# A state-space scan's input product du*B: from VectorE's multiply with spread rows to TensorE matmuls against diagonals of B

## The chip, the cores and the metric

One Trainium2 chip, all 8 cores, one program. Each core works on its own four of the 32 sequences (256 tokens of 128 features) and there is no traffic between cores. The metric is the device time in microseconds of the slowest core. Engine names in the profile: PE is TensorE (PEld its weight loads), DVE is VectorE, ACT is ScalarE, POOL is GpSimd, SP is SyncE.

## The reference

A two-layer decoder: layer 0 is a Mamba block, cross attention with 8 head pairs, and a mixture of 8 experts; layer 1 is self attention, cross attention and a second mixture of experts. Only the Mamba block is touched. Cut to what matters:

```python
x_dbl = u @ x_proj_w
delta, b, c = jnp.split(x_dbl, [D_INNER, D_INNER + D_STATE], axis=-1)
delta = jax.nn.softplus(delta @ dt_proj_w + dt_proj_b)
a = -jnp.exp(A_log)                               # 256 channels, 16 states

def step(h, inp):
    u_t, d_t, b_t, c_t = inp
    h = jnp.exp(d_t[:, :, None] * a) * h + d_t[:, :, None] * b_t[:, None, :] * u_t[:, :, None]
    y_t = jnp.einsum('bds,bs->bd', h, c_t)
    return (h, y_t)
```

The term `d_t * u_t * b_t` (the kernel's `du` times B, for each channel, state and token) is what is computed in another way.

## The kernel before

Each core's 256 tokens are two **streams** t = 0 and 1 of 128 tokens (two sequences of 64). Both go through the same list of steps (`program`, L168), and every engine alternates between the streams by a hand-written table, `TURNS` (L186): so many steps of stream 0, so many of stream 1, and so on. Each engine executes its queue strictly in that order; semaphores tie the engines together. PSUM is split into four banks for each stream (`at(t, i)`).

The scan of a stream runs in 8 steps s of two states each (`PAIR`, `STEPS`). The 256 channels lie on the 128 partitions in two halves, so a step works on 128 x (2 states x 2 halves x 128 tokens) = 128x512 values:

- `spread` (PE, L559): for every second step, eight small bf16 matmuls copy four rows of B into bank 3 and four rows of C into bank 1, on all 128 partitions. B and C are first split into three bf16 parts (`bc_split`, DVE L1008 to L1012).
- `decay` (ACT, L798): four exponentials. `copy_c` (ACT, L827): the C rows from PSUM to SBUF, every second step.
- `scan` (DVE): the product of `du` with the B rows into bank 2 (L991), and then the recurrence (L999) from the decay and bank 2 into `state` (in the tile `swept`).
- `weigh` (POOL, L927): state times C. For stream 1 in all but the last step POOL also adds the two states (L930).
- `add` (PE): matmuls with the identity that sum the weighed states into y in bank 0: two of 128x256 in a step, and one where POOL has added them.

Ahead of a stream's scan stands `steps` (delta, du, B and C; `late` holds delta and du); after it `gate_y` and `mix` (DVE L1051 to L1060) form the output and the next norm. Stream 0's scan runs first, beside the keys and values of the cross attention (`keys0`, `values_c`); stream 1's scan runs beside stream 0's cross attention (`queries0`, `scores0`, softmax, `probs`, `values0`, `out0`). Behind both stands stream 0's first mixture of experts. `WARM` (L208) puts matmuls without use ahead of some PE steps.

A float32 matmul appears as two PE records in the trace, and a bf16 one as one.

## Time and profile before

| | us |
|---|---|
| runs (median of 3) | 170.93 (170.84 to 171.66) |
| the profiled execution | 170.61 |
| its span, slowest core (7) | 168.9 |
| spans of the 8 cores | 164.7 to 168.9 |
| busy, core 7: PE / PEld | 147.4 / 117.3 |
| busy, core 7: DVE / ACT / POOL | 122.5 / 75.5 / 41.0 |

All times of single instructions are of core 7, in us from the start of its span; 1.7 us of the execution lie outside the span. Busy time of PE counts a matmul from its start to the end of its pass through the array, so records overlap, and the spacing of starts tells what the queue can take. The granted TensorE clock of core 7 reads 1.00 in every stage.

### The profile page before, as it was taken

The numbers are of one execution on the slowest core, as the hardware profiler recorded it, in microseconds if no ns is written. First come the engines' busy times: TensorE is split into PE (matmuls) and PEld (weight loads), VectorE is DVE, ScalarE is ACT, GpSimd is POOL, SyncE is SP. The second block draws the span as 40 slices with busy tenths as digits, with TensorE's granted clock in tenths as the row PEclk, the third lists the DMA queues.
The fourth block names the chain that finished last, engine by engine and source line by source line (L and its number), as shares of the span: only waits on it lengthen the run. The fifth ranks groups of instructions, "written<-read, shape, count | busy, mean of one in ns | idle before, by whom it ended". The sixth has DMA issues, their size and how long they took to land.

```text
span 168.9 us, 3586 instructions; the slowest of 8 cores (164.7 to 168.9 us)
## 1 busy us (share of the span) xinstructions
PE 147.4 (87%) x1368; PEld 117.3 (69%) x1368; DVE 122.5 (73%) x337; ACT 75.5 (45%) x202; POOL 41.0 (24%) x59
## 2 busy tenths in 40 slices
PE   7799669968798868999998799898799899889994
PEld 2387535856385556799987299685469779788993
DVE  0444799887999997599977998886795765545852
ACT  3135795945984890144251072351147135342310
POOL 5200066551497399200205000201200200100000
PEclk9999999999999999999999999999999999999999
DMA  3998999996000000000000000000000000000001
GB/s 118 238 288 238 332 327 349 379 306 276 8 4 0 4 2 0 0 4 0 0 6 0 4 0 0 4 2 0 4 2 0 4 0 0 0 4 0 0 0 35
DMA packets 2195, 12.40 MB, mean 73 GB/s; under 512 B 377, under 2 KB 1026, under 8 KB 1666
## 3 DMA queue, kind: packets, MB, share of 16 engines
q1 hardware_dynamic: 1744, 11.71, 22.0%
q10 hardware_dynamic: 434, 0.47, 0.8%
q8 instruction: 11, 0.18, 0.4%
q14 instruction: 6, 0.05, 0.1%
...
## 4 chain that ended last, share of the span: by engine, by line
PE 29%; issue 22%; DVE 7%; POOL 6%; POOLq 0%; ACT 0%; DVEq 0%
PE ps L452 27%; POOL swept L927 3%; POOL swept L930 1%; PE ps L625 1%; DVE xn L982 1%; POOL rstd L908 1%; PE ps L466 1%; DVE swept L999 1%; DVE late L1093 1%; DVE x_res L1186 1%; DVE stats L975 1%; POOL x_res L916 0%; DVE gated L1157 0%; DVE Kx L1036 0%; DVE row_sum L1072 0%
## 5 line engine op out<-in xcount | busy, mean ns | idle before, releaser
L452 PE MATMUL ps<-xT,pack_moe 128*128 128x128 f32 x256 | 34.7, 279 | 0.4 <-ACT xT L776 0.4
L452 PEld LDWEIGHTS ps<-xT,pack_moe 128*128 128x128 f32 x256 | 31.1, 192 | 2.4 <-issue 2.1
L927 POOL TENSOR_TENSOR swept<-swept,c_copy 128x512 f32<-128x512 f32 x16 | 20.3, 1271 | 27.4 <-DVE swept L999 24.9
L908 POOL TENSOR_TENSOR rstd<-var_eps,half 128x1 f32<-128x1 f32 x12 | 6.6, 549 | 66.6 <-DVE var_eps L977 66.6
L798 ACT ACTIVATE decay<-late,pack_mamba 128x128 f32<-128x128 f32 x64 | 20.3, 395 | 2.3 <-DVE late L1022 2.3
L999 DVE TENSOR_TENSOR_SCAN swept<-decay,ps 128x512 f32<-128x512 f32 x16 | 19.5, 1220 | 2.1 <-ACT decay L798 0.5
L452 PE MATMUL ps<-swept,ident 128*128 128x256 f32 x50 | 14.5, 404 | 4.2 <-POOL swept L930 2.2
L1186 DVE SCALAR_TENSOR_TENSOR x_res<-ps,gate,x_res 128x128 f32<-128x128 f32 x32 | 11.2, 349 | 9.6 <-PE ps L452 8.6
L776 ACT COPY xT<-ps 128x128 f32<-128x128 f32 x12 | 3.2, 265 | 25.4 <-PE ps L466 25.3
L452 PEld LDWEIGHTS ps<-swept,ident 128*128 128x128 f32 x50 | 8.4, 189 | 8.7 <-POOL swept L927 4.7
L452 PE MATMUL ps<-pack_moe,pack_front 128*128 128x128 f32 x96 | 14.1, 283 | 0.2
L452 PE MATMUL ps<-pack_moe,swept 128*128 128x128 f32 x96 | 13.8, 280 | 0.1
L452 PEld LDWEIGHTS ps<-pack_moe,pack_front 128*128 128x128 f32 x96 | 12.0, 191 | 1.1 <-issue 0.7
L452 PEld LDWEIGHTS ps<-pack_moe,swept 128*128 128x128 f32 x96 | 12.0, 191 | 0.7 <-issue 0.5
L991 DVE TENSOR_TENSOR ps<-late,ps 128x512 f32<-128x512 f32 x16 | 11.1, 694 | 1.4 <-PE ps L452 0.7
L452 PE MATMUL ps<-warm 128*128 128x512 bf16 x34 | 10.6, 447 | 1.2 <-DVE warm L1195 1.2
L836 ACT ACTIVATE scores<-scores 128x512 f32<-128x512 f32 x12 | 7.5, 631 | 9.4 <-DVE scores L1067 4.8
L867 ACT ACTIVATE gated<-ps 128x256 f32<-128x256 f32 x16 | 6.1, 384 | 9.8 <-PE ps L452 9.8
L840 ACT COPY probsT<-ps 128x512 f32<-128x512 f32 x12 | 6.9, 586 | 2.9 <-PE ps L625 2.8
L872 ACT ACTIVATE swept<-ps,pack_moe 128x128 f32<-128x128 f32 x16 | 4.6, 367 | 7.1 <-PE ps L452 7.1
L452 PE MATMUL ps<-bc_split,sel 96*128 96x128 bf16 x64 | 4.9, 219 | 2.9 <-DVE ps L991 2.5
L452 PEld LDWEIGHTS ps<-warm 128*128 128x128 bf16 x34 | 3.3, 109 | 5.5 <-issue 2.5
...
## 6 DMA issues: line engine op xcount, KB each, us to landing
...
pack_shape<-in_shape SPq DMA_DIRECT2D x1, 326.0 KB, 13.9
```

The lines of the kernel that those rows point to most:

```text
L452: return pe.matmul(out_ap, lhsT, rhs, start=start, stop=stop)
L776: act.copy(xT[:, cols(t)], at(t, norm_bank(l), P)).then_inc(xT_ready[t], 1)
L798: ins = act.activation(decay[:, s % RING, i, c, :], delta[:, c, cols(t)], ACT.Exp, scale=a_neg[:, c, n:n + 1])
L836: act.activation(rows_of(t, j), rows_of(t, j), ACT.Exp).then_inc(exp_done[t], 1)
L840: act.copy(probsT[:, t, j * HP // 2:(j + 1) * HP // 2].rearrange("p h q -> p (h q)"), at(t, probs_bank(k) + j)).then_inc(pT_ready[t], 1)
L867: act.activation(gated[:, t, e % RING, :], at(t, e % RING, C0 * P), ACT.Tanh, scale=0.5).then_inc(tanh_done[t], 1)
L872: ins = act.activation(hidden[t][:, e % RING, c, :], at(t, bank_slot(m, e) % RING)[:, c * P:(c + 1) * P], ACT.Relu, bias=b_1[:, e, c:c + 1])
L908: pool.tensor_tensor(rstd[:, t:t + 1], var_eps[:, t:t + 1], half[:, t:t + 1], ALU.pow).then_inc(rstd_ready[t], 1)
L927: pool.tensor_tensor(weighed[:, s % RING], state[:, s % RING], c_rows, ALU.mult).then_inc(hc_done[t], 1)
L991: dve.tensor_tensor(at(t, 2).rearrange("p (i c t) -> p i c t", i=PAIR, c=NC), du[:, :, cols(t)].unsqueeze(1).to_broadcast([P, PAIR, NC, P] ...
L999: dve.tensor_tensor_scan(state[:, s % RING].rearrange("p i c t -> p (i c t)"), decay[:, s % RING].rearrange("p i c t -> p (i c t)"), at(t, 2),
L1186: dve.scalar_tensor_tensor(x_res[:, t, :], at(t, 3, D), gate[:, t, e:e + 1], x_res[:, t, :], ALU.mult, ALU.add).then_inc(acc_done[t], 1)
```

## The change

1. **The product goes to PE.** `du` is transposed on PE (`turn_du`) and copied to SBUF by DVE (`duT`: tokens on partitions). `step_inputs` also computes B with tokens on partitions (two matmuls of 128x16), which DVE copies to `b_tok`. For every second step DVE makes four diagonal matrices (`diagonal`: identity times a column of `b_tok`, 128x512, both inputs in SBUF). `feed` multiplies `duT` by two of them: two float32 matmuls of 128x256 for a scan step, into banks 3 and 2 in turn, so that a step's product can be made while the step before is scanned. The scan reads its bank. DVE's product L991 is gone, and so are the B rows of `spread`.
2. **Fewer pair sums on POOL.** POOL adds the two states of stream 1 in steps 0 to 4 only (`SUMMED` = 5); in steps 5 and 6 PE sums both, as it did in step 7.
3. **Queues.** New `TURNS` for four engines, and four of the seven `WARM` entries are gone (15 matmuls of 128x512, bf16).

```diff
 def scan(t):
-    steps = [("spread", t, 0)]
+    steps = [("turn_du", t), ("spread", t, 0), ("feed", t, 0), ("feed", t, 1)]
     for s in range(STEPS):
         steps += [("decay", t, s)]
         if s % 2 == 0:
             steps.append(("copy_c", t, s // 2))
             if s // 2 + 1 < STEPS // 2:
                 steps.append(("spread", t, s // 2 + 1))
-        steps += [("scan", t, s), ("weigh", t, s)]
+        steps.append(("scan", t, s))
+        if s % 2 == 0 and s // 2 + 1 < STEPS // 2:
+            steps.append(("diagonal", t, s // 2 + 1))
+        if s + 2 < STEPS:
+            steps.append(("feed", t, s + 2))
+        steps.append(("weigh", t, s))
...
 WARM = {
-    ("norm", 0, 1): 4,
-    ("norm", 0, 2): 4,
-    ("probs", 0, 0, 0): 2,
-    ("queries0", 0, 0): 5,
...
                 for c in range(NC):
-                    ins = mm(bc, w_xbc[:, c, :], u_act[:, c, cols(t)], c == 0, c == NC - 1)
+                    mm(bc, w_xbc[:, c, :], u_act[:, c, cols(t)], c == 0, c == NC - 1)
+                for c in range(NC):
+                    ins = mm(b_bank(t), u_act[:, c, cols(t)], w_xbc[:, c, 0:N], c == 0, c == NC - 1)
...
+            def turn_du(t):
+                pe.wait_ge(fed[t], 3)
+                for c in range(NC):
+                    ins = pe.transpose(at(t, 0)[:, c * P:(c + 1) * P], du[:, c, cols(t)], ident)
+                ins.then_inc(duT_done[t], 1)
+
+            def feed(t, s):
+
+                if s == 0:
+                    pe.wait_ge(fed[t], 4)
+                if s % 2 == 0:
+                    pe.wait_ge(fed[t], diagonal_fed(s // 2))
+                if s >= 2:
+                    pe.wait_ge(scan_done[t], s - 1)
+                b_diagonal = diagonals(t, s // 2)[:, s % 2 * PAIR:(s % 2 + 1) * PAIR]
+                for c in range(NC):
+                    ins = mm(bu_bank(t, s).rearrange("p (i c t) -> p c i t", i=PAIR, c=NC)[:, c], duT[t][:, c * P:(c + 1) * P], b_diagonal)
+                ins.then_inc(bu_done[t], 1)
...
-                if t == 1 and s < STEPS - 1:
+                if t == 1 and s < SUMMED:
                     pool.wait_ge(hc_done[t], weighed_by(t, s))
                     pool.tensor_tensor(weighed[:, s % RING, 0], weighed[:, s % RING, 0], weighed[:, s % RING, 1], ALU.add).then_inc(hc_done[t], 1)
...
-                b_rows = at(t, 3)[:, s % 2 * PAIR * P:(s % 2 + 1) * PAIR * P].rearrange("p (i t) -> p i t", i=PAIR)
-                dve.tensor_tensor(at(t, 2).rearrange("p (i c t) -> p i c t", i=PAIR, c=NC), du[:, :, cols(t)].unsqueeze(1).to_broadcast([P, PAIR, NC, P]),
-                                  b_rows.unsqueeze(2).to_broadcast([P, PAIR, NC, P]), ALU.mult).then_inc(bu_done[t], 1)
...
+                dve.wait_ge(duT_done[t], 1)
+                dve.tensor_copy(duT[t], at(t, 0, NC * P)).then_inc(fed[t], 1)
+
+            def diagonal(t, g):
+                if g >= 2:
+                    dve.wait_ge(bu_done[t], 2 * (g - 1))
+                dve.tensor_tensor(diagonals(t, g), ident.unsqueeze(1).to_broadcast([P, GROUP, P]),
+                                  b_tok[t][:, g * GROUP:(g + 1) * GROUP].unsqueeze(2).to_broadcast([P, GROUP, P]), ALU.mult).then_inc(fed[t], 1)
```

DVE's queue from stream 0's `steps` into its scan. Before:

```order
L1012 TENSOR_TENSOR bc_split<-bc_res,bc_mid 32x128
L1015 TENSOR_SCALAR y_sum<-u_act,pack_mamba 128x256 x2
L1017 TENSOR_SCALAR pack_mamba<-a_exp 128x32
L1020 SCALAR_TENSOR_TENSOR late<-ps,early 128x2x128
L1021 TENSOR_TENSOR late<-late,u_act 128x2x128
L1022 MEMSET late 128x2x2
L991 TENSOR_TENSOR ps<-late,ps 128x512
L999 SCALAR_TENSOR_TENSOR swept<-decay,ps 128x512
```

And now (`scores<-ident,probsT` is a set of diagonals, `probsT<-ps` the copies of B and of du transposed):

```order
L1041 TENSOR_TENSOR bc_split<-bc_res,bc_mid 32x128
L1060 TENSOR_TENSOR scores<-ident,probsT 128x512
L1045 TENSOR_SCALAR y_sum<-u_act,pack_mamba 128x256 x2
L1047 TENSOR_SCALAR pack_mamba<-a_exp 128x32
L1050 SCALAR_TENSOR_TENSOR late<-ps,early 128x2x128
L1051 TENSOR_TENSOR late<-late,u_act 128x2x128
L1053 MEMSET late 128x2x2
L1055 COPY probsT<-ps 128x256
L1027 SCALAR_TENSOR_TENSOR swept<-decay,ps 128x512
L1060 TENSOR_TENSOR scores<-ident,probsT 128x512
L1027 SCALAR_TENSOR_TENSOR swept<-decay,ps 128x512 x2
```

The first diagonals stand ahead of delta and du, the products are gone, and a set of diagonals follows every second scan.

PE's queue from the sixth step of stream 0's scan to stream 1's first B and C rows. Before (`swept,ident` are the additions to y, `bc_split,sel` the spread rows, `early`, `u_act` and the first `pack_mamba` stream 1's `steps`, `ctxT,pack_keys` stream 0's keys):

```order
L452 MATMUL ps<-swept,ident 128x256 x2
L452 MATMUL ps<-early 128x128 x2
L452 MATMUL ps<-u_act,early 128x128 x4
L452 MATMUL ps<-u_act,pack_mamba 96x128 x2
L452 MATMUL ps<-bc_split,sel 128x128 x8
L452 MATMUL ps<-swept,ident 128x256 x6
L452 MATMUL ps<-ctxT,pack_keys 128x128 x8
L452 MATMUL ps<-swept,ident 128x256 x2
L452 MATMUL ps<-bc_split,sel 128x128 x8
```

And now (`scores,probsT` is a feed, `ident,late` the transposition of du):

```order
L473 MATMUL ps<-bc_split,sel 128x128 x4
L473 MATMUL ps<-scores,probsT 128x2x128 x2
L473 MATMUL ps<-swept,ident 128x256 x2
L473 MATMUL ps<-scores,probsT 128x2x128 x2
L473 MATMUL ps<-early 128x128 x2
L473 MATMUL ps<-u_act,early 128x128 x4
L473 MATMUL ps<-u_act,pack_mamba 96x128 x2
L473 MATMUL ps<-pack_mamba,u_act 128x16 x2
L473 MATMUL ps<-swept,ident 128x256 x4
L473 MATMUL ps<-ctxT,pack_keys 128x128 x8
L585 MATMUL ps<-ident,late 128x128 x2
L473 MATMUL ps<-swept,ident 128x256 x2
```

Stream 1's `steps` stood ahead of three and a half scan steps' work of stream 0; now they stand behind the last feed. The transposition of stream 1's du, which waits for DVE, stands ahead of stream 0's last addition.

DVE's queue where stream 1's scan begins, before:

```order
L977 TENSOR_SCALAR var_eps<-mean_var 128x1
L991 TENSOR_TENSOR ps<-late,ps 128x512
L999 SCALAR_TENSOR_TENSOR swept<-decay,ps 128x512
L982 TENSOR_SCALAR xn<-x_mix,mean_var,rstd 128x128
L991 TENSOR_TENSOR ps<-late,ps 128x512
```

And now:

```order
L1012 TENSOR_SCALAR var_eps<-mean_var 128x1
L1027 SCALAR_TENSOR_TENSOR swept<-decay,ps 128x512
L1017 TENSOR_SCALAR xn<-x_mix,mean_var,rstd 128x128
L1060 TENSOR_TENSOR scores<-ident,probsT 128x512
```

The second set of stream 1's diagonals follows stream 0's `xn` directly.

## Rows read from the trace of the kernel before

**Rows 1.** Busy time in five stretches: us, busy (records) by engine, clock, DMA.

```profile
19.80:37.40 17.60, 14.14 (x86) 9.94 (x84) 15.74 (x19) 13.96 (x42) 8.88 (x7) 1.00 1.01 342
37.40:43.70 6.30, 4.85 (x35) 3.45 (x33) 5.25 (x16) 3.85 (x11) 1.81 (x2) 1.00 0.54 211
43.70:57.20 13.50, 12.39 (x128) 8.62 (x128) 12.77 (x19) 10.06 (x27) 9.42 (x10) 1.00 0.00 1
57.20:68.10 10.90, 8.28 (x112) 6.16 (x112) 9.25 (x16) 6.15 (x15) 8.69 (x9) 1.00 0.01 2
68.10:168.90 100.80, 91.99 (x953) 78.59 (x953) 71.64 (x242) 33.68 (x94) 8.60 (x15) 1.00 0.01 3
```

**Rows 2.** The page's costliest groups: busy, mean ns, idle before and its releaser.

```profile
L927 POOL TENSOR_TENSOR swept<-swept,c_copy 128x512 f32<-128x512 f32 x16 | 20.3, 1271 | 27.4 <-DVE swept L999 24.9
L798 ACT ACTIVATE decay<-late,pack_mamba 128x128 f32<-128x128 f32 x64 | 20.3, 395 | 2.3 <-DVE late L1022 2.3
L999 DVE TENSOR_TENSOR_SCAN swept<-decay,ps 128x512 f32<-128x512 f32 x16 | 19.5, 1220 | 2.1 <-ACT decay L798 0.5
L991 DVE TENSOR_TENSOR ps<-late,ps 128x512 f32<-128x512 f32 x16 | 11.1, 694 | 1.4 <-PE ps L452 0.7
```

**Rows 3.** Timeline, start of stream 0's scan: start, us, what, idle before.

```profile
16.87 0.28 DVE L1012 TENSOR_TENSOR bc_split<-bc_res,bc_mid 32x128 bf16<-32x128 f32 x1
...
18.09 0.42 DVE L1020 SCALAR_TENSOR_TENSOR late<-ps,early 128x256 f32<-128x256 f32 x1 [0.20 <-ACT early L810]
18.41 1.13 PE L452 MATMUL ps<-ctxT,pack_keys 128*128 128x128 f32 x8 [1.46 <-issue]
18.55 0.43 DVE L1021 TENSOR_TENSOR late<-late,u_act 128x256 f32<-128x256 f32 x1
...
19.14 0.98 ACT L798 ACTIVATE decay<-late,pack_mamba 128x128 f32<-128x128 f32 x3 [0.82 <-DVE late L1022]
...
20.54 1.22 DVE L999 TENSOR_TENSOR_SCAN swept<-decay,ps 128x512 f32<-128x512 f32 x1
```

**Rows 4.** Timeline, stream 1's steps and what follows them on PE.

```profile
30.30 0.71 PE L452 MATMUL ps<-early 1*128 1x128 f32 x4
...
32.37 0.61 PE L452 MATMUL ps<-bc_split,sel 96*128 96x128 bf16 x8
...
32.82 1.08 PE L452 MATMUL ps<-swept,ident 128*128 128x256 f32 x4
...
34.22 1.13 PE L452 MATMUL ps<-swept,ident 128*128 128x256 f32 x4 [0.32 <-POOL swept L927]
...
36.15 1.22 DVE L999 TENSOR_TENSOR_SCAN swept<-decay,ps 128x512 f32<-128x512 f32 x1 [0.50 <-DVE ps L991]
...
37.29 1.95 PE L452 MATMUL ps<-ctxT,pack_keys 128*128 128x128 f32 x16
...
39.07 1.03 PE L452 MATMUL ps<-swept,ident 128*128 128x256 f32 x4
```

**Rows 5.** Timeline, VectorE and GpSimd side by side at three places.

```profile
37.45 1.27 POOL L927 TENSOR_TENSOR swept<-swept,c_copy 128x512 f32<-128x512 f32 x1 [1.19 <-DVE swept L999]
...
37.91 0.89 DVE L1010 CAST bc_split<-bc_res 32x128 bf16<-32x128 f32 x1
...
44.90 0.32 DVE L982 TENSOR_SCALAR xn<-x_mix,mean_var,rstd 128x128 f32<-128x128 f32 x1
...
45.06 1.29 POOL L927 TENSOR_TENSOR swept<-swept,c_copy 128x512 f32<-128x512 f32 x1 [1.37 <-DVE swept L999]
...
54.89 1.04 POOL L936 TENSOR_TENSOR scores<-scores,row_sum 128x512 f32<-128x512 f32 x1
...
55.57 0.91 DVE L1078 TENSOR_TENSOR scores<-scores,row_sum 128x512 f32<-128x512 f32 x1
```

**Rows 6.** Timeline, stream 0's output and the start of stream 1's scan.

```profile
39.84 0.43 DVE L1021 TENSOR_TENSOR late<-late,u_act 128x256 f32<-128x256 f32 x1
...
42.05 0.29 DVE L1060 TENSOR_TENSOR x_mix<-x_in,ps 128x128 f32<-128x128 f32 x1 [0.66 <-PE ps L452]
...
43.76 1.22 DVE L999 TENSOR_TENSOR_SCAN swept<-decay,ps 128x512 f32<-128x512 f32 x1
...
46.34 1.24 PE L452 MATMUL ps<-warm 128*128 128x512 bf16 x5
...
47.42 1.95 PE L452 MATMUL ps<-xT,pack_attn 128*128 128x128 f32 x16
```

**Rows 7.** Timeline, softmax of stream 0 and the scan step after it.

```profile
51.21 0.67 DVE L1064 TENSOR_REDUCE row_max<-ps 128x8 f32<-128x512 f32 x1
...
57.18 1.22 DVE L999 TENSOR_TENSOR_SCAN swept<-decay,ps 128x512 f32<-128x512 f32 x1
```

**Rows 8.** The chain that ended last, from stream 1's scan to the experts.

```profile
57.18 1.23 DVE swept L999
...
58.48 1.27 POOL swept L927
...
59.83 0.72 POOL swept L930
...
64.71 1.24 POOL swept L927
65.95 0.04 issue
65.99 1.15 PE ps L452 x4
67.14 0.02 issue
67.16 0.43 DVE y_sum L1051
...
68.35 0.33 PE ps L466
```

**Rows 9.** Durations of single additions to y: ns min/median/max, starts, shape.

```profile
L452 PE MATMUL ps<-swept,ident x5: 379/379/382, 36.6 to 39.3; 128*128 128x256 f32 x5
```

**Rows 10.** Timeline of PE where stream 0's experts begin.

```profile
68.52 0.62 PE L452 MATMUL ps<-pack_shape,y_sum 128*128 128x128 f32 x4
69.08 1.13 PE L452 MATMUL ps<-xT,pack_moe 128*128 128x128 f32 x8
```

More of the change, by code:

```diff
@@ L48 @@
 STEPS = N // PAIR
+SUMMED = 5
 RING = 3
@@ L396, in cols, with diagonals, b_bank, diagonal_fed @@
             return slice(t * P, (t + 1) * P)
+        duT = [probsT[:, t].rearrange("p h q -> p (h q)")[:, 0:NC * P] for t in range(STREAMS)]
+        b_tok = [probsT[:, t].rearrange("p h q -> p (h q)")[:, NC * P:NC * P + N] for t in range(STREAMS)]
+        GROUP = 2 * PAIR
+        def diagonals(t, g):
+            return scores[:, t, g % 2 * GROUP * P:(g % 2 + 1) * GROUP * P].rearrange("p (i t) -> p i t", i=GROUP)
+        def b_bank(t):
+            return ps[:, 2, P:P + N] if t == 0 else ps[:, 7, 3 * P:3 * P + N]
+        def diagonal_fed(g):
+            return 2 if g == 0 else 4 + g
+        def bu_bank(t, s):
+            return at(t, 3 - s % 2)
         def norm_bank(l):
@@ L410, in weighed_by @@
         def weighed_by(t, s):
-            return s + 1 if t == 0 else 2 * s + 1
+            return s + 1 + (0 if t == 0 else min(s, SUMMED))
         def summed_by(t, s):
-            return s + 1 if t == 0 else min(2 * s + 2, 2 * STEPS - 1)
+            return s + 1 + (0 if t == 0 else min(s + 1, SUMMED))
         def pairs(j):
@@ L580, in add_states @@
                 pe.wait_ge(hc_done[t], summed_by(t, s))
-                pieces = PAIR if t == 0 or s == STEPS - 1 else 1
+                pieces = PAIR if t == 0 or s >= SUMMED else 1
                 for i in range(pieces):
@@ L766, in _ @@
             fill(bank(5), WARM_CONV)
-            run("tensor", {"keep_warm": keep_warm, "steps": steps_of, "spread": spread, "add": add_states, "keys0": keys0, "values_c": values_of_context, "context": context, "gate_y": gate_y, "norm": norm, "queries0": queries0,
+            run("tensor", {"keep_warm": keep_warm, "steps": steps_of, "turn_du": turn_du, "feed": feed, "spread": spread, "add": add_states, "keys0": keys0, "values_c": values_of_context, "context": context, "gate_y": gate_y, "norm": norm, "queries0": queries0,
                  "scores0": scores0, "probs": probs, "values0": values0, "out0": out0, "project1": project1, "queries_x": queries_x,
@@ L1007, in steps_of @@
                 c = cols(t)
+                dve.tensor_copy(b_tok[t], b_bank(t))
                 link(dve.tensor_copy(bc_split[:, c], bc))
@@ L1214, in _ @@
             dve.wait_ge(u_ready, NC)
-            run("vector", {"steps": steps_of, "scan": scan_step, "masks": masks, "context": context, "gate_y": gate_y, "mix": mix, "stats": stats_of, "norm": norm, "max0": max0,
+            run("vector", {"steps": steps_of, "scan": scan_step, "diagonal": diagonal, "masks": masks, "context": context, "gate_y": gate_y, "mix": mix, "stats": stats_of, "norm": norm, "max0": max0,
                  "shift0": shift0, "sum0": sum0, "out0": out0, "rotate": rotate, "max1": max1, "scale_out": scale_out, "out1": out1,
```

39 lines of the change are left out of this document (16 added, 23 removed), and 11 rows, old and new, of the table TURNS.

## The prediction, made before the changed kernel ran

> **What bounds the kernel now.** Read first the busy time by stretches [rows 1]. Up to 68.1 us the two scans run, and DVE is the fullest engine of three of the four stretches: 15.74 of 17.60 us in stream 0's scan, 12.77 of 13.50 in the first half of stream 1's. PE shows 14.14, 4.85, 12.39 and 8.28 us, in sum 39.7 of 48.3, so 8.6 us of it are idle. Behind 68.1 us PE is busy for 92.0 of 100.8 us, and the changed queue is nearly the same there. So the question is when PE reaches stream 0's experts: at 69.08 us now [rows 10]. What the scans save or lose up to there I pass on to the end one for one.
>
> Next, the groups [rows 2]: a scan step costs DVE a product of 0.69 and a recurrence of 1.22, about 2.0 us with the gaps, ACT four exponentials in 1.3 (three of them take 0.98 [rows 3]), POOL 1.27, and for stream 1 another 0.72. Last, the chain [rows 8]: at the end of stream 1's scan it runs through POOL, 1.27 + 0.72 + gaps = 2.05 us a step, then PE's last addition, DVE's gating and the norm.
>
> **What the change takes off.** DVE loses 16 products of 0.69: 11.1 us. It gains 8 sets of diagonals of the same 128x512 shape (0.69 each while nothing holds them up, 5.5), two copies of 128x256 from PSUM (about 0.42, as L1020's 128x256 takes [rows 3]) and two tiny ones (some 0.2): 1.2. Net −4.4 us on DVE. POOL loses two pair sums, −1.5 us. On their own these two would shorten the stretch.
>
> **What it puts on PE.** One float32 matmul of 128x256 is two records. Four of them span 1.03 us when they start behind other work, and one lasts 0.38, so starts are (1.03 − 0.38)/3 = 0.217 us apart [rows 4, 9]: one `feed`, four records, holds the queue for 0.87 us, like one addition to y; started after a wait it takes 1.13 to the end. Added: 16 feeds, 13.9; two transpositions of du, four records of 128 columns each, 0.111 apart (16 take 1.78 us, 37.29 to 39.07 [rows 4]), 0.55 each with the start, 1.1; B by tokens, 8 records, at most 0.9 at the same spacing, since its weights are as large (nothing shows a 16-column matmul behind full weights; the lower bound is 0.3, by its columns); two more additions in steps 5 and 6, 0.9. Sum 16.8. Removed: B rows, half of 0.45 us (32.37 to 32.82 [rows 4]) eight times, 1.8, and 15 warming matmuls, five of them 1.24 [rows 6], 3.7. **Net +11.3 us of work against 8.6 us of idle time**: PE is overfull by 2.7 us before a single wait is counted. Part of the busy time is the tail of a matmul (0.38 − 0.22) ahead of a wait, some 20 times, 3 us, that could be filled; so the bare sum allows −0.5 to +2.7. PE becomes the bound of the scans; what decides is how the queue falls. I carry it on through five points.
>
> *1. Start of stream 0's scan.* DVE copies B (0.2) and makes the first diagonals (0.69) ahead of delta, which started only 0.20 us after its own release: everything from delta on moves by 0.83, du ends at 19.81 instead of 18.98 [rows 3]. Then, on PE: transpositions to 20.4; stream 1's second keys, 0.9, to 21.3; C rows 0.22; the feed begins at 21.5 and ends at 22.6. First recurrence 22.6 instead of 20.54: **2.1 late**.
>
> *2. Stream 0's scan.* Two feeds, C rows and two value matmuls (4 records of 512, 0.43 each by the same rate) bring PE to 25.2. From there 6 feeds, 5 additions and two sets of C rows, 11 x 0.87 + 0.44 = 10.0: last feed issued 35.25, last recurrence 35.5 to 36.7; before, it was 36.15 to 37.37 [rows 4]. PE's period is 1.85 us a step, against DVE's 2.0 before: the scan itself **wins back 2.8**.
>
> *3. What stood under it.* Stream 1's `steps` took PE from 30.30 to 32.37, hidden beside DVE [rows 4]. They now follow the last feed: 35.25 + 2.07 + 0.45 = 37.8. Abs on ACT (0.4), then DVE: copy 0.2, the splitting 1.41 (as at the start), diagonals 0.69, delta and du 0.9: du is there at 41.6, against 40.27 [rows 6]. Its transposition stands ahead of stream 0's last addition: that ends at 42.15 + 0.87 + 0.17 = 43.2, against 40.10 [rows 4]. `x_mix` 45.1 (was 42.05), stream 1's first recurrence 46.05 (was 43.76 [rows 6]): **2.3 late**. This is the place where the gain of point 2 is lost.
>
> *4. A port.* [Rows 5] show what diagonals of two SBUF inputs can meet. The cast L1010 began while POOL's multiply ran from 37.45 to 38.72 and took 0.89, to 38.80 (it takes 0.22 otherwise: at 16.39 its start and the next op's are 0.22 apart, and the splitting ends at 17.15 [rows 3]); L1078, with two SBUF inputs as the diagonals have, began under a POOL operation that ended at 55.93 and itself ended 0.55 us later, 0.91 instead of 0.69. The product that is removed had one input in PSUM, and ran beside POOL at 0.69 all along. So an operation of this kind that begins second waits for POOL to finish. The Trainium skill says the same of this pair (SBUF — State Buffer, "SBUF: two separate sides"): the shared ports are an exclusive lock, and the later of the two is blocked for the whole instruction. By that rule, which the trace agrees with, a DVE operation that begins first is not slowed; without it the diagonals would cost 0.69 everywhere and the next sentence's term would be nought. Stream 1's second set comes behind `xn`, 0.4 us after the recurrence, and POOL's weighing starts 0.08 after it: the set ends at 47.27 + 0.08 + 1.27 + 0.55 = 49.17 instead of 48.3. It gates feed 2, in front of the queries on PE: 50.1 against 47.42, **2.7 late**. The other sets follow a recurrence directly (0.04 us, POOL 0.08), and I take DVE as first, as `xn` at 44.90 was ahead of POOL at 45.06 and kept its 0.32 [rows 5]; POOL is then held 0.6, which its own slack on PE's queue covers in stream 0's scan (0.2 to 0.4 us spare).
>
> *5. Softmax and the end.* The row maximum starts at 53.5 (51.9 + 1.39 for the scores), was 51.21. From it to the recurrence took 5.97 us [rows 7]; now one recurrence lies inside (+1.26) and the product is gone (−0.77): next recurrence 60.0 against 57.18, **2.8 late**. Diagonals to 61.9, weighing 61.9 to 63.2, pair sum 63.9, addition 64.4, feed 7 to 65.3, then on PE `out0` and the context keys, 1.8 + 0.7 (were in POOL's shadow), additions 5 and 6, 1.7, and 7, 0.9: y is complete at 70.5, against 67.14 [rows 8]: 3.4 late. Behind it 1.94 us passed to the experts' start [rows 8, 10], with the norm's transposition after the gating; now it stands ahead, 1.5: PE starts the experts at 72.05 instead of 69.08. **+3.0 us.**
>
> Against the profiled execution (170.61, of which the span is 168.9): 173.6. That execution is 0.3 below the median of the runs, 170.93; as a median I say **173.9**. The removed warming costs nothing: it stood where the feeds now keep PE busy, and the granted clock reads 1.00 throughout [rows 1].
>
> **Rivals.**
> - *PE packs tighter (faster side).* The same work without idle time: the lower end of the bare sum, −0.5, less 0.6 if B by tokens costs 0.3. DVE is relieved by 4.4 and POOL by 1.5, so nothing else need be late. It decides where PE's idle time between 20 and 70 us falls under 1 us. Against it: each of points 1, 3 and 5 holds a stretch in which PE waits for a serial chain through DVE and ACT (0.4, 0.4 and 1 us), and the first feed 2 in stream 1 as well. 169.8 to 170.4.
> - *In between, no change that shows:* the chains of points 4 and 5 give way (scores ready while DVE has time, out0 in PE's gaps) and only point 3's 2.3 or less stays, partly made good by POOL's 1.5: 170.4 to 171.8.
> - *POOL gets the ports first.* The 0.04 us between the two starts is less than anything in [rows 5]. Then each set behind a recurrence lasts 1.27 + 0.55 instead of 0.69, +1.2. DVE then needs 2 x 1.26 + 1.9 = 4.4 us for two steps, more than PE's 3.7, and passes it: three sets in stream 0's scan cost 3 x 0.7 = 2.1, the last set of stream 1 another 1.3. +3.4: 177.3.
>
> **Chances.** My reading, 172 to 175.3: 0.5. POOL first (175.3 to 178): 0.18. No change: 0.17. PE tight: 0.15. Under 0.5% (0.85 us) a measurement of this kernel can hardly be told from no change. Faster 0.15, same 0.17, slower 0.68. The range leaves out the outer part of both ends: 170.1 to 177.
>
> **What would show it.** In the changed profile: first recurrence near 22.6 and the last of stream 0 near 36.7; recurrences 1.85 us apart with idle time on DVE released by PE; stream 1's `steps` on PE after 35; 0.69 or 1.8 us for a set of diagonals tells point 4 from the third rival; the first expert matmul near 72. I am wrong if PE shows idle time of several us in the scans (then a feed is cheaper than 0.87), or if the experts start late and the end does not follow.

## The result, and the profile after

| | before | after |
|---|---|---|
| runs, us | 170.92 (170.84 to 171.66) | 174.85 (174.59 to 176.51) |
| ratio, 95% interval | | 1.0254 [1.0204, 1.0303] |
| profiled execution, its span | 170.61, 168.9 (core 7) | 174.59, 172.9 (core 0) |
| busy PE / DVE / ACT / POOL | 147.4 / 122.5 / 75.5 / 41.0 | 158.1 / 119.2 / 75.0 / 41.6 |

Some executions of every kernel here are disturbed for a long part on one die; times and counts of runs below leave those out.

The change made the kernel 2.5% slower; 173.9 was forecast. To see where, cut each core's time at marks that both traces have: the first matmul that makes B and C (14.63 us on core 7 before, 14.31 on core 0 after), single recurrences (numbered 0 to 7 in stream 0 and in stream 1), and the first expert matmul:

| stretch | before | after | |
|---|---|---|---|
| first B and C matmul to the first recurrence | 5.90 | 7.29 | +1.39 |
| stream 0's first to last recurrence | 15.62 | 13.33 | −2.29 |
| to stream 1's first | 7.61 | 10.07 | +2.46 |
| to stream 1's fifth | 13.42 | 14.24 | +0.82 |
| to stream 1's last | 6.19 | 5.44 | −0.75 |
| to the experts | 5.71 | 6.67 | +0.96 |
| **scans, in sum** | 54.45 | 57.04 | **+2.6** |
| **experts' start to the end** | 99.81 | 101.53 | **+1.7** |

After the change the scans' part is the same on every core within 0.05, but for core 2 with a halved clock at their start. The last line is not: 99.93 to 99.97 on six cores, 101.53 and 101.55 on cores 0 and 7, the two slowest. (The rest of the difference in time, −0.3, is that core 0 reached its first B and C matmul earlier than core 7 had.) Busy time by stretches answers to [rows 1]:

```profile
20.40:36.15 15.75, 15.66 (x83) 12.34 (x81) 12.77 (x13) 12.29 (x37) 9.86 (x7) 1.00 1.00 337
36.15:44.95 8.80, 8.80 (x57) 7.34 (x56) 5.18 (x19) 5.76 (x17) 1.33 (x2) 1.00 0.34 121
44.95:59.20 14.25, 12.98 (x128) 10.50 (x127) 12.55 (x17) 8.62 (x24) 10.63 (x11) 1.00 0.00 1
59.20:70.70 11.50, 10.02 (x120) 8.12 (x118) 8.09 (x15) 6.84 (x16) 7.63 (x7) 1.00 0.01 2
70.70:172.90 102.20, 93.37 (x952) 79.99 (x952) 71.69 (x241) 33.16 (x93) 8.61 (x15) 0.98 0.01 3
```

PE has 0.1 us idle from 20.4 to 45, where it had 3.5 + 1.5 before, and 2.8 in all four stretches against 8.6. In stream 0's scan DVE has fallen from 15.74 of 17.60 to 12.77 of 15.75. And the last row reads 0.98, which read 1.00. The page's groups, as [rows 2]:

```profile
L962 POOL TENSOR_TENSOR swept<-swept,c_copy 128x512 f32<-128x512 f32 x16 | 21.7, 1361 | 25.6 <-DVE swept L1027 25.5
L1027 DVE TENSOR_TENSOR_SCAN swept<-decay,ps 128x512 f32<-128x512 f32 x16 | 19.4, 1215 | 4.9 <-PE ps L473 4.7
L473 PE MATMUL ps<-scores,probsT 128*128 128x256 f32 x64 | 16.9, 388 | 1.4 <-DVE scores L1060 1.3
```

The recurrence waited 2.1 us in sum before; now 4.9, and 4.7 of them for PE. The weighing's mean went from 1271 to 1361 ns. The timeline of core 0 (start, us, what, idle before) at the places of [rows 3 to 8, 10]; add 0.32 to set it beside before:

```profile
18.15 0.42 DVE L1050 SCALAR_TENSOR_TENSOR late<-ps,early 128x256 f32<-128x256 f32 x1
...
20.48 1.95 PE L473 MATMUL ps<-scores,probsT 128*128 128x256 f32 x8
...
21.60 1.22 DVE L1027 TENSOR_TENSOR_SCAN swept<-decay,ps 128x512 f32<-128x512 f32 x1 [1.61 <-PE ps L473]
...
26.46 0.67 DVE L1060 TENSOR_TENSOR scores<-ident,probsT 128x512 f32<-128x512 f32 x1
26.62 1.63 POOL L962 TENSOR_TENSOR swept<-swept,c_copy 128x512 f32<-128x512 f32 x1 [0.74 <-DVE swept L1027]
...
34.77 0.71 PE L473 MATMUL ps<-early 1*128 1x128 f32 x4
34.93 1.22 DVE L1027 TENSOR_TENSOR_SCAN swept<-decay,ps 128x512 f32<-128x512 f32 x1 [0.17 <-PE ps L473]
...
41.21 1.03 PE L473 MATMUL ps<-swept,ident 128*128 128x256 f32 x4
...
44.03 0.29 DVE L1099 TENSOR_TENSOR x_mix<-x_in,ps 128x128 f32<-128x128 f32 x1 [0.66 <-PE ps L473]
...
45.00 1.22 DVE L1027 TENSOR_TENSOR_SCAN swept<-decay,ps 128x512 f32<-128x512 f32 x1
...
46.30 1.28 POOL L962 TENSOR_TENSOR swept<-swept,c_copy 128x512 f32<-128x512 f32 x1 [0.63 <-DVE swept L1027]
46.38 1.76 DVE L1060 TENSOR_TENSOR scores<-ident,probsT 128x512 f32<-128x512 f32 x1
...
48.19 1.13 PE L473 MATMUL ps<-scores,probsT 128*128 128x256 f32 x4 [1.27 <-DVE scores L1060]
...
52.44 0.69 DVE L1103 TENSOR_REDUCE row_max<-ps 128x8 f32<-128x512 f32 x1 [1.23 <-PE ps L473]
...
59.24 1.21 DVE L1027 TENSOR_TENSOR_SCAN swept<-decay,ps 128x512 f32<-128x512 f32 x1
...
66.91 2.86 PE L473 MATMUL ps<-swept,ident 128*128 128x256 f32 x12
...
69.80 0.42 DVE L1090 TENSOR_TENSOR y_sum<-y_sum,ps 128x256 f32<-128x256 f32 x1 [0.28 <-PE ps L473]
...
71.35 1.06 PE L473 MATMUL ps<-xT,pack_moe 128*128 128x128 f32 x8
```

What is to be seen: the diagonals at 26.46 start 0.16 us before POOL and keep their 0.67, and POOL's weighing takes 1.63. At 46.38 they start 0.08 after it and take 1.76, and PE stands still for 1.27. From 34.77 PE makes stream 1's steps; of the scan DVE has only the last recurrence left beside them; before, three were still to come.

The other half of the result stands behind the experts' start. Two stretches on core 0, and the same two on core 5, which did the same work:

```profile
95.90:99.20 3.30, 2.13 (x23) 0.78 (x21) 2.96 (x9) 0.27 (x1) 0.00 (x0) 1.00 0.00 0
99.20:102.60 3.40, 3.40 (x19) 3.33 (x16) 2.70 (x10) 1.53 (x3) 0.00 (x0) 0.50 0.00 0
```

```profile
95.90:99.20 3.30, 2.15 (x22) 0.95 (x23) 2.96 (x9) 0.27 (x1) 0.00 (x0) 1.00 0.00 0
99.20:102.60 3.40, 3.40 (x32) 3.40 (x33) 3.19 (x13) 2.46 (x6) 0.00 (x0) 1.00 0.00 0
```

On core 0 the granted clock stood at 0.50 (1.2 GHz) from 99.2 to 102.6, and PE got through 19 records where core 5 got through 32. Ahead of it PE had been busy 2.13 of 3.30 us, since stream 0's last self attention scores wait for `q`, idle 1.17 at 97.29. Core 5 had the same wait (2.15 of 3.30 busy) and kept its clock. Such a stretch at 1.2 GHz is called a fall from here on.

That the other three runs had it too is inferred. A mean clock of 0.97 to 0.99, as their slowest cores show, doesn't tell by itself, since many cores have a fall near 8 us as well, ahead of the first B and C matmul. But that matmul stands at 15.02 us at the latest in any trace, and 15.02 + 57.04 + 99.97 = 172.0; the slowest cores' spans were 172.9 to 174.8.

The kernel before wasn't free of falls either. Core 7, whose rows were read ahead of the change, had none, but core 3 of the same execution had one in the scans, and lost 0.2 us by it (54.65 instead of 54.45):

```profile
55.80:59.10 3.30, 1.88 (x73) 1.57 (x71) 3.07 (x4) 2.92 (x8) 2.21 (x3) 1.00 0.02 5
59.10:62.50 3.40, 3.40 (x13) 3.05 (x14) 3.19 (x4) 2.60 (x6) 3.21 (x4) 0.50 0.01 2
```

### The profile page after: what moved, and what is told of

Read it like the earlier page. It is cut to its first block, busy times and chain, and to the rows that moved or that the text cites. A ratio compares the mean times of both kernels' runs of the same rounds, so it can differ in the third digit from the quotient of the medians.

```text
span 172.9 us, 3648 instructions; the slowest of 8 cores (168.0 to 172.9 us)
## 1 busy us (share of the span) xinstructions
PE 158.1 (91%) x1401; PEld 130.3 (75%) x1401; DVE 119.2 (69%) x333; ACT 75.0 (43%) x202; POOL 41.6 (24%) x57
## 4 chain that ended last, share of the span: by engine, by line
PE 51%; issue 29%; DVE 9%; POOL 5%; DMA 2%; ACT 2%; POOLq 0%; DVEq 0%
PE ps L473 48%; POOL rstd L943 2%; DMA x_in<-in_x 2%; DVE xn L1017 1%; PE ps L487 1%; DVE swept L1027 1%; DVE scores L1060 1%; POOL swept L962 1%; DVE stats L1010 1%; ACT decay L833 1%; DVE V L1084 1%; DVE late L1132 1%; POOL scores L971 1%; DVE mean_var L1011 1%; PE ps L660 1%
## 5 line engine op out<-in xcount | busy, mean ns | idle before, releaser
L473 PE MATMUL ps<-xT,pack_moe 128*128 128x128 f32 x256 | 36.1, 287 | 0.4 <-ACT xT L811 0.4
L473 PEld LDWEIGHTS ps<-xT,pack_moe 128*128 128x128 f32 x256 | 32.5, 199 | 2.2 <-issue 2.1
L962 POOL TENSOR_TENSOR swept<-swept,c_copy 128x512 f32<-128x512 f32 x16 | 21.7, 1361 | 25.6 <-DVE swept L1027 25.5
L473 PE MATMUL ps<-scores,probsT 128*128 128x256 f32 x64 | 16.9, 388 | 1.4 <-DVE scores L1060 1.3
L473 PEld LDWEIGHTS ps<-scores,probsT 128*128 128x128 f32 x64 | 11.5, 190 | 4.1 <-DVE scores L1060 1.5
L473 PEld LDWEIGHTS ps<-swept,ident 128*128 128x128 f32 x54 | 9.8, 190 | 2.3 <-POOL swept L965 1.0
L473 PE MATMUL ps<-warm 128*128 128x512 bf16 x19 | 6.7, 500 | 1.2 <-DVE warm L1234 1.2
L660 PE MATMUL ps<-ident,scores 128*128 128x128 f32 x48 | 7.0, 275 | 0.0
```

What stands on the lines that cost most here:

```text
L473: return pe.matmul(out_ap, lhsT, rhs, start=start, stop=stop)
L660: ins = pe.transpose(at(t, probs_bank(k) + j)[:, i * P:(i + 1) * P], scores[:, t, h * P:(h + 1) * P], ident)
L962: pool.tensor_tensor(weighed[:, s % RING], state[:, s % RING], c_rows, ALU.mult).then_inc(hc_done[t], 1)
```

## The experiments

The stretch from the first B and C matmul to the experts is called the scans, the rest the tail. Experiments 9 to 12 ran on another chip than 1 to 8. The kernel before was run again beside each group: medians 170.74 (1 to 4), 170.90 (5 to 8) and 170.58 (9 to 12).

**1. Is the tail's loss the clock?** Eight instead of three warming matmuls in that gap.

```diff
 WARM = {
-    ("scores1", 0, 1, 0): 3,
+    ("scores1", 0, 1, 0): 8,
```

> The changed kernel with five more warming matmuls (8 instead of 3, bf16 128x512) ahead of stream 0's self-attention scores, where PE stood idle for 1.2 us near 96 us. They fit into that gap. Theory (half of what the forecast missed is the clock): on the cores where the granted clock fell for 3.4 us behind this gap (cores 0 and 7, experts' start to the end 101.5 us instead of 99.9) it does not fall, every core needs about 99.9 us there, and the time drops from 174.85 to about 173.3 us. Rival (the fall has another cause, or it costs nothing on the slowest core): time unchanged within 0.4 us, or slower by up to 0.5 us because the filling delays PE.

Measured: 173.28 (172.92 to 173.88), 1.0134 [1.007, 1.0198], as expected. Scans 57.03; tail 99.92 to 99.98 on all eight cores. The gap is full and the clock stays:

```profile
95.28 1.90 PE L473 MATMUL ps<-warm 128*128 128x512 bf16 x8
97.26 0.39 PE L473 MATMUL ps<-turn 128*128 128x256 bf16 x2
```

So 1.6 us of the loss came from the clock and 2.6 from the scans, as the marks say.

**2. Did the removed warming cause it?** The four removed entries are put back.

```diff
 WARM = {
+    ("norm", 0, 1): 4,
+    ("norm", 0, 2): 4,
+    ("probs", 0, 0, 0): 2,
+    ("queries0", 0, 0): 5,
     ("scores1", 0, 1, 0): 3,
```

> The changed kernel with the four removed warming entries put back (15 matmuls of 128x512, bf16, 0.21 us apart: 3.2 us of PE work in the scans' stretch). Theory (PE's queue is the bound between 20 and 71 us): the experts start 2 to 3 us later than 71.3 us, time 177 to 178 us. Rival (the chains through DVE, ACT and POOL bound the stretch and PE has room): under 1 us slower, 175 to 175.8 us. Rival two (the warming was needed for the clock): faster than 174.85.

Measured: 174.40 (174.25 to 174.78), 1.0185 [1.0129, 1.0242]: not 2 to 3 us slower but 0.45 faster, as the second rival had it. The scans grew by 1.1 (58.13), and nearly all of it is the five matmuls ahead of the queries; the others lie in waits:

```profile
47.34 1.03 PE L477 MATMUL ps<-warm 128*128 128x512 bf16 x4
...
48.90 1.13 PE L477 MATMUL ps<-scores,probsT 128*128 128x256 f32 x4 [0.42 <-DVE scores L1064]
49.86 1.24 PE L477 MATMUL ps<-warm 128*128 128x512 bf16 x5
50.94 1.95 PE L477 MATMUL ps<-xT,pack_attn 128*128 128x128 f32 x16
```

The first four stand where PE would have waited for the held diagonals. So the removal of the warming gained 1.1 us in the scans. In the tail it is another matter: no core of the profile fell there (99.92 to 100.06), though PE was idle 1.16 us ahead of the scores as before, and the slowest spans of the four runs, 172.5 to 173.1, are no longer than scans and tail without a fall. With the warming back, the 1.6 us of the tail are gone. Whether the warming did that, or only the shift of all later work by 1.1 us, eight cores in one profile don't tell; in experiment 6, which has no warming and is 0.95 later, three of eight cores fell in the tail, none of them the slowest. A gap makes a fall possible and doesn't settle it.

**3. The held diagonals.** Stream 1's second set goes right behind the copy of `du`, ahead of stream 0's gating.

```diff
-    steps = [("turn_du", t), ("spread", t, 0), ("feed", t, 0), ("feed", t, 1)]
+    steps = [("turn_du", t), ("spread", t, 0), ("feed", t, 0), ("feed", t, 1)] + [("diagonal", t, 1)] * (t == 1)
...
-        if s % 2 == 0 and s // 2 + 1 < STEPS // 2:
+        if s % 2 == 0 and s // 2 + 1 < STEPS // 2 and (t, s) != (1, 0):
```

> The changed kernel with stream 1's second set of diagonals made directly behind the copy of du transposed, ahead of the gating of stream 0's y, instead of behind the norm's last operation, where it lasted 1.76 us because POOL was weighing. Theory (the shared ports): the set lasts 0.67 us, feed 2 of stream 1 starts at about 46.9 instead of 48.2 us, the gating of y is 0.25 us later, and about 0.9 us (0.5 to 1.3) arrives at the experts' start; time about 174.0 us. Rival (what is late there is PE's queue anyway): the experts start within 0.3 us of 71.3, time 174.6 to 175.1.

Measured: 172.74 (171.98 to 173.5), 1.0107 [1.0032, 1.0182]; scans 55.56, −1.48, all between stream 1's first and fifth recurrence (12.70 against 14.24). That is more than the 0.5 to 1.3 expected.

```profile
42.12 0.68 DVE L1060 TENSOR_TENSOR scores<-ident,probsT 128x512 f32<-128x512 f32 x1
...
47.18 1.03 PE L473 MATMUL ps<-scores,probsT 128*128 128x256 f32 x4
...
48.05 1.95 PE L473 MATMUL ps<-xT,pack_attn 128*128 128x128 f32 x16
```

0.68 instead of 1.76, and PE goes on without a wait. The edit does two things: it takes away the collision, 1.08 us of hold, and it has the set ready earlier, which would account for the other 0.4; they weren't tried apart. The set after it now begins second, at 49.44 under POOL's weighing, and takes 1.17 instead of 0.67, so the gain already bears a new collision. The tail was 101.54 to 101.58 on cores 0, 1 and 5, with the lower clock from 96.3 on two and from 123.8 on the third. The four runs fall in two pairs: 171.98 and 172.04, 173.44 and 173.50, 1.5 apart; in both of the first pair the slowest core's mean clock was 1.00, in the others 0.97 and 0.99.

**4. What does the float32 feed cost?** Transposed du and the diagonals rounded to bf16; the product is computed less precisely.

```diff
-        duT = [probsT[:, t].rearrange("p h q -> p (h q)")[:, 0:NC * P] for t in range(STREAMS)]
+        duT = [probsT[:, t].rearrange("p h q -> p (h q)")[:, 0:NC * P // 2].bitcast(BF16) for t in range(STREAMS)]
```

(and the diagonals' tile in the same way)

> The changed kernel with du transposed and the diagonals rounded to bfloat16, so the product loses precision (this changes the output): a feed is two records of 256 columns instead of four, 16 x 0.43 = 7 us less on PE in the scans' stretch, everything else the same. Theory (PE's queue is the bound and a float32 feed costs too much): the experts start 3.5 to 6 us earlier than 71.3, time 169 to 171.5 us, at or under the kernel before. Rival (serial chains through DVE, ACT and POOL set the stretch, the PE sum is a coincidence): under 2 us earlier, time 173 to 174.5 us.

Measured: median 171.55 of eight runs (170.93 to 173.09), 1.005 [1.0008, 1.0091]. Scans 53.12, −3.9, below the 54.45 of before; but six of eight cores had the lower clock in the tail (101.50 to 101.57), so the time lies just above the range expected (169 to 171.5). Core 7 fell in the scans instead (54.69).

```profile
20.82 0.60 PE L473 MATMUL ps<-scores,probsT 128*128 128x256 bf16 x4
...
24.31 0.38 PE L473 MATMUL ps<-scores,probsT 128*128 128x256 bf16 x2
```

A feed is two records 0.11 us apart, 0.22 in the queue instead of 0.87. The Trainium skill (FP8 and Floating Point Precision, "TensorE Precision Notes") says that true float32 takes four passes through the array; the trace agrees, 0.87 / 0.22. Sixteen feeds give back 10.4 us of PE's time, not the 7 expected, which halved a feed where it is a quarter; and only 3.9 arrive: behind that DVE and ACT set the pace again (the recurrence's idle time is 2.7 us, 1.8 of it for ACT's decay).

**5. The pair sums.** `SUMMED` 7 instead of 5.

```diff
-SUMMED = 5
+SUMMED = 7
```

> The changed kernel with the old number of pair sums on POOL (steps 0 to 6 of stream 1, two more sums of 0.72 us, two fewer additions of 0.43 us on PE). Theory (at the end of stream 1's scan the additions wait in PE's queue and POOL has time to spare): experts' start 0.3 to 0.7 us earlier than in the changed kernel. Rival (POOL is still in the chain that ends the scans, as before the change): 0.5 to 1.4 us later.

Measured: 175.03 (174.85 to 175.26), 1.0252 [1.0207, 1.0297]; on the cores without a lower clock the scans took 57.4, 0.4 more: neither the 0.3 to 0.7 less of the theory nor quite the rival's 0.5 to 1.4 more. The chain through the additions was not the whole of it (core 3; subtract 0.42 to set it beside after):

```profile
68.63 1.04 POOL L979 TENSOR_TENSOR Kx<-kT,pack_shape 128x512 f32<-128x512 f32 x1
68.73 1.13 PE L473 MATMUL ps<-swept,ident 128*128 128x256 f32 x4 [0.28 <-POOL swept L962]
...
69.63 0.55 POOL L943 TENSOR_TENSOR rstd<-var_eps,half 128x1 f32<-128x1 f32 x1
70.22 0.34 DVE L1017 TENSOR_SCALAR xn<-x_res,mean_var,rstd 128x128 f32<-128x128 f32 x1 [1.29 <-POOL rstd L943]
70.59 0.42 DVE L1090 TENSOR_TENSOR y_sum<-y_sum,ps 128x256 f32<-128x256 f32 x1
```

The additions end 0.3 earlier, at 69.86, but on DVE the gating stands behind stream 0's `xn`, which waits for POOL's `rstd`, and that stands behind the two pair sums and `Kx`. Part 2 of the change, the fewer pair sums, was worth 0.4 us. In addition six cores had the lower clock from about 70 us, behind these waits; they spent up to 0.5 us more in the scans and 0.8 to 1.2 us more in the tail.

**6. Stream 1's steps on PE before stream 0's seventh feed**, as in the kernel before they stood early.

```diff
-        1, 1, 1, 1, 4, 2, 13, 1, 4, 1, 1, 2, 3, 2, 1, 1, 3, 2, 1, 7, 4, 3, 4, 3, 1, 1, 3, 1,
+        1, 1, 1, 1, 4, 2, 10, 1, 7, 1, 1, 2, 3, 2, 1, 1, 3, 2, 1, 7, 4, 3, 4, 3, 1, 1, 3, 1,
```

> The changed kernel with stream 1's steps on PE ahead of stream 0's feed 6, where the kernel before had them, instead of behind feed 7; nothing else moves. Theory (PE's queue is the bound, so work moved inside it only trades places): the last recurrence of stream 0 ends 2.0 to 2.5 us later, stream 1's first recurrence within 0.8 us of before, experts' start within 0.8 us of the changed kernel. Rival (the place of the steps alone costs the 2.5 us between the two scans): stream 1's first recurrence and the experts start 1.5 to 2.5 us earlier, time about 172.7 us.

Measured: 174.40 (174.23 to 174.65), 1.0214 [1.0173, 1.0254]. Stream 0's scan takes 15.53 (+2.2), the turn to stream 1 8.83 (−1.24), the scans 58.0 (+0.95); the theory had within 0.8. The steps hold up the next feed by their whole length:

```profile
32.38 0.71 PE L473 MATMUL ps<-early 1*128 1x128 f32 x4
...
34.81 1.11 PE L473 MATMUL ps<-scores,probsT 128*128 128x256 f32 x4
...
36.01 1.22 DVE L1027 TENSOR_TENSOR_SCAN swept<-decay,ps 128x512 f32<-128x512 f32 x1 [1.76 <-POOL swept L962]
```

(The feed that the recurrence waits for ends at 35.92; POOL is named wrongly.) PE had 0.1 us of idle time in this whole stretch, so work moved inside it only trades places.

**7. Experiments 3 and 1 together**, with no other edit.

> The earlier second set of diagonals and the filled gap together. Theory (the two causes are separate and both real): from the first B and C matmul to the experts' start 55.6 us as with the set alone, 99.9 us behind it on every core, time about 171.8 us (174.85 minus 1.5 minus 1.6). Rival (the fall of the clock moves to another gap): 172.7 us as without the filling.

Measured: 173.17 (171.99 to 173.23), 1.0146 [1.0088, 1.0204]: a miss, 171.8 was expected, and in time it is the rival's. Scans 55.56 as in 3. Tail 99.94 to 100.06 on six cores and 101.56 to 101.58 on cores 4 and 5, now from 123.8 and 124.5, behind stream 1's scores (core 4):

```profile
120.50:123.80 3.30, 2.37 (x24) 0.89 (x22) 2.96 (x9) 0.27 (x1) 0.00 (x0) 1.00 0.00 0
123.80:127.20 3.40, 3.40 (x17) 3.40 (x17) 2.73 (x11) 2.10 (x6) 0.00 (x0) 0.50 0.01 2
```

In experiment 3 core 5 had already fallen at this second gap of the same kind. With the first gap filled, the falls at the second are left.

**8. All steps of stream 1 far ahead.** PE makes its `steps` directly behind stream 0's; DVE's and ACT's shares are split and moved into stream 0's scan; stream 1's first decay and first recurrence no longer wait for all eight of stream 0's steps, but for seven; the gap of 1 is filled. The core of the edit:

```diff
-    steps += [("steps", t)] + scan(t) + [("gate_y", t)]
+    steps += [("steps", t), ("diag0", t), ("delta", t), ("copy_du", t)] + scan(t) + [("gate_y", t)]
...
+MOVES = {
+    "tensor": (
+        ("steps", 1), ("steps", 0), ("keys0", 1, 0), ("turn_du", 0), ("keys0", 1, 1), ("feed", 0, 1), ("values_c", 1, 1), ("add", 0, 1),
```

> A version with the queues rearranged: stream 1's steps directly behind stream 0's on PE (where PE waited 1.5 us for the context), its splitting, diagonals, delta and du on VectorE in the gaps of stream 0's scan, its first recurrence directly behind stream 0's last, the two stream-0 keys behind the last addition, the gap before the scores filled; 8 feeds for each stream as in the change. Theory (PE's queue was badly used at the turn from one scan to the other: 10.1 us from the last recurrence of stream 0 to the first of stream 1, against 7.6 before): under 3 us between these two, experts' start 2 to 4 us earlier than 57.0 us behind the first B and C matmul, that is 53 to 55, time 169 to 171 us, at or under the kernel before. Rival (VectorE, now with 3.6 us more inside stream 0's scan, becomes the bound): stream 0's last recurrence 3 us later and the experts' start within 1 us of 57, time 172.5 to 174 us.

Measured: 172.92 (172.54 to 173.8), 1.0143 [1.0071, 1.0214]. Stream 1's first recurrence comes 1.5 us behind stream 0's last instead of 10.1, but the next four take 21.05 instead of 14.24, and the scans are only 0.5 shorter (56.53). That is neither the theory's 53 to 55 nor the rival's way: stream 0's last recurrence comes 1.25 us later, not 3, though the time is inside the rival's range. Where the gain stays (core 4; subtract 0.30 to set it beside after):

```profile
16.87 0.71 PE L495 MATMUL ps<-early 1*128 1x128 f32 x4
...
42.46 0.29 DVE L1125 TENSOR_TENSOR x_mix<-x_in,ps 128x128 f32<-128x128 f32 x1 [1.12 <-PE ps L495]
...
45.24 1.22 DVE L1049 TENSOR_TENSOR_SCAN swept<-decay,ps 128x512 f32<-128x512 f32 x1 [1.76 <-ACT decay L855]
...
46.38 0.32 DVE L1039 TENSOR_SCALAR xn<-x_mix,mean_var,rstd 128x128 f32<-128x128 f32 x1
```

`x_mix` is 1.9 earlier, but `xn` stands on DVE behind a recurrence that waits for ACT's decay, and that behind ACT's copies of the keys; so `xn` is at its old place (46.08 against 46.14), and stream 0's row maximum comes only 0.5 earlier (51.95 against 52.44). Which order of the queues would keep the gain wasn't tried. But the row at 16.87 shows a place on PE where stream 1's steps delay nothing at first: there PE had waited for the context, one part of stream 1's keys is moved behind the first two feeds, and the first recurrence comes 7.29 us behind the first B and C matmul, as without them.

**9 to 12. Both gaps filled**, with the warming ahead of the scores of both streams at 8:

```diff
-    ("scores1", 0, 1, 0): 3,
-    ("scores1", 1, 1, 0): 4,
+    ("scores1", 0, 1, 0): 8,
+    ("scores1", 1, 1, 0): 8,
```

9 adds it to experiment 4:

> The bf16 feeds (du transposed and the diagonals rounded to bf16, so the product is computed less precisely than in the kernel before) with eight instead of three warming matmuls ahead of stream 0's last self attention scores, and eight instead of four ahead of stream 1's. In the run of the bf16 feeds alone the stretch from the first B and C matmul to the experts took 53.1 us, 1.3 less than in the kernel before, but six of eight cores showed half the clock for 3.4 us from about 94 us and lost 1.6 us there. Theory (the clock fell in the gap ahead of the self attention scores, and the filling keeps it up): stretch 53.1, 99.9 to 100.1 behind it on all cores, 169.3 to 169.9 as a median, faster than the kernel before by 0.6 to 0.9%. Rival (the lower clock only moves to another gap): some cores keep 101.5 behind the experts' start, and the time stays at 171 to 172.

10 to experiment 3:

> Stream 1's second diagonals ahead, eight warming matmuls ahead of stream 0's last self attention scores, and now eight instead of four ahead of stream 1's, where two cores still showed half the clock from about 124 us. Stretch to the experts 55.6 as before. Theory (each fall stands right behind a gap on PE, and both are filled now): 99.9 to 100.1 us behind the experts' start on all eight cores, 171.8 to 172.2 as a median. Rival (falls come wherever the remaining gaps are): some core again at 101.5, 172.7 to 173.3.

11 to the kernel before:

> Control: the kernel before with the same two fillings (eight for three and eight for four warming matmuls ahead of the self attention scores). Its cores showed no lower clock behind the experts' start (99.8 us on all eight), so the filling has nothing to win: 170.7 to 171.1, no change. If it became faster by more than 0.5%, the filling would be worth something by itself, and the gain of the filled version of the changed kernel could not be put down to the clock.

12 joins 3 and 4 with it:

> All that the runs pointed to at once: bf16 feeds (the product computed less precisely), stream 1's second diagonals right behind the copy of du, and both fillings. If the two savings add, the stretch to the experts is 53.1 - 1.5 = 51.6 us; with bf16 feeds PE is no longer the tight engine between stream 1's first and fifth recurrence (13.3 us there against 14.2), so I expect only a part, 0.5 to 1.5: stretch 51.6 to 52.6, tail 99.9 to 100.1, 168.0 to 169.3, faster than the kernel before by 1.0 to 1.7%. Rival (another gap, another fall): 169.7 to 171.

| | runs | ratio | scans | tail |
|---|---|---|---|---|
| 9 | 169.38 (169.24 to 171.36) | 0.9956 [0.9897, 1.0014] | 53.1; 54.7 to 54.8 on four cores | 99.91 to 99.97 |
| 10 | 171.68 (171.4 to 172.24) | 1.0065 [1.0043, 1.0087] | 55.56 | 99.91 to 100.05 |
| 11 | 171.11, 171.38 | | 54.4 on most | 99.80 to 101.38 |
| 12 | 168.50 (168.29 to 168.50) | 0.9866 [0.9817, 0.9915] | 52.13 | 99.91 to 99.99 |

10 came just below its range (171.8 to 172.2), 1.5 below experiment 7, or 0.8% in the ratio to the kernel before, with the same scans: that is what the falls had cost. 9 came in its range in time, but its interval doesn't tell it from the kernel before. In 9 no core falls in the tail any more, but four cores now fall in the scans, behind the wait for the held diagonals that experiment 3 removes (core 1):

```profile
42.50:45.30 2.80, 1.46 (x13) 1.27 (x13) 2.80 (x3) 0.27 (x1) 2.10 (x3) 1.00 0.00 0
45.30:48.70 3.40, 3.40 (x36) 2.78 (x36) 1.69 (x2) 3.36 (x10) 3.32 (x3) 0.50 0.02 5
```

They weren't the slowest cores in that execution. In 12, where that wait is gone as well, no core falls anywhere in its scans or its tail, and the kernel is faster than the one before by 1.3% [0.9, 1.8], within the range expected, at the price of bf16 rounding in `du*B`. The control, 11, has only two runs and no interval; they lie at and above the upper end of what was expected (170.7 to 171.1) and in the range of the kernel before beside them (170.18 to 171.38). So nothing says that the filling is worth something by itself. Its work isn't shorter: from the experts' start to the last write of `x_res` 97.80 to 97.84 us on all cores, as before (97.81 to 97.84); what is longer on cores 0, 3 and 6 is the rest, 3.40 to 3.54 instead of 1.97, up to the landing of the last output. What delayed that landing stays open.

## Why the prediction was right, and where not

The time, 174.85, stands 0.95 above the forecast; in the profiled execution's own numbers 174.59 against 173.6. That 1.0 is a sum of misses: the scans grew by 2.6 where 3.0 was said (−0.4), the tail by 1.7 where nothing was said (+1.7), and the slowest core started its work 0.3 earlier (−0.3). So the number is nearer than the account behind it by luck: the scans' part was understood, the tail's was not.

- **Which engine bounds:** right. PE idle 2.8 us instead of 8.6, the recurrence waiting for PE, DVE slacker: its busy time fell by 3.3 where 4.4 was said; the held set is longer by 1.1, and so is the cast of the mask, which is held too (last section). (Of the rows before, DVE is the fullest engine in all four stretches, not in three.)
- **Point 1,** first recurrence at 22.6: it came at 21.9 in before's time, 1.4 late, not 2.1. The step "everything from delta on moves by 0.83" failed: delta started at 18.47 instead of 18.09, 0.38 later. The 0.20 in its row is time that DVE stood idle ahead of it, so it is slack and comes off. The copy and the diagonals moved what follows them by 0.68, less than their durations in sum, since starts of neighbours on DVE overlap by some 0.1. The rest is the transposition of du: it was priced as four records, 0.55, but it is two and holds PE's queue for 0.27 (19.09 to 19.36), so a float32 transposition is one record where another float32 matmul is two. Keys, C rows and the first feed follow in the order that was said, with the feed at 20.8 instead of 21.5. B by tokens holds the queue 0.37 us for a stream, near the upper bound: its matmuls of 16 columns behind full weights start 0.11 us apart.
- **Point 2:** right in kind, 0.5 too large: 2.3 won between the first and last recurrence, said 2.8. The period is 1.90, said 1.85; before it was 2.23 (15.62 / 7), not 2.0.
- **Point 3:** right, the place where the gain is lost. Stream 1's steps follow the last feed, y comes at 42.6 (said 43.2), `x_mix` at 44.35 (45.1), the first recurrence at 45.3 (46.05): all 0.6 to 0.75 early. That isn't point 1's error handed on: where the steps begin on PE only 0.16 of it is left (35.09, said 35.25). It arises behind them: du is there at 41.2 (said 41.6), and its transposition is again shorter than 0.55. Late in stream 0's scan no place for the steps is free (experiment 6); ahead of it there is one (experiment 8), but no version tried turns it into more than 0.5 us.
- **Point 4:** right in mechanism and place, and in the size of the hold. The second set took 1.76 and ended 0.56 behind POOL's weighing (said 0.55), 1.08 over its time alone; moving it away gave 1.5 (experiment 3). The queries came 2.1 late, said 2.7. The other sets start first and keep 0.66 to 0.69; POOL is held 0.36 instead of 0.6. With that the rival "POOL gets the ports first" is refuted. The Trainium skill (SBUF — State Buffer, "Who interferes with whom") has issue order decide who blocks; the two places in the timeline above agree, 0.16 us ahead and 0.08 behind.
- **Point 5:** next recurrence at 59.6 (said 60.0), y complete at 70.1 (70.5), experts at 71.7 (72.05). +2.6 where +3.0 was said. The row maximum had come 0.7 early, at 52.8; from it to the recurrence passed 6.8 us, not the 6.5 said.
- **The tail:** wrong. "The removed warming costs nothing ... the granted clock reads 1.00 throughout" and "what the scans save or lose I pass on to the end one for one". I read the clock's 1.00 in the kernel before as a property of the tail, whose code hardly changes. It was that of one core in one execution; core 3 of the same execution had a fall in the scans. The gap ahead of the scores is there before as well, on core 7 with the clock at 1.00 behind it:

```profile
93.60:96.90 3.30, 2.14 (x23) 0.82 (x22) 2.96 (x9) 0.27 (x1) 0.00 (x0) 1.00 0.02 5
```

After the change two cores fell behind it, and no term of the sum held this 1.6 us. "The removed warming costs nothing" is open for the tail: with it back the loss was gone (experiment 2), without a sign of what in it mattered. The kernel before may lose the same now and then. Of its eleven runs beside experiments 9 to 12 the two with a mean clock of 0.98 on the slowest core are the longest, 170.98 and 171.38; but beside experiments 1 to 4 the three longest of eleven, 171.69 to 171.97, show 1.00 there, so something else adds as much. Why the same gap is followed by a fall more often in the changed kernel isn't shown.
- **PE packs tighter, no change:** refuted at 57.04 against 54.45. Of the versions tried only those with bf16 feeds, at a quarter of the price, have shorter scans than the kernel before.
